# Attention steps in 64-row matmul halves, with transposes by DMA and half of the weight quantisation on GpSimd

**Profile.** One profiled execution on the slowest core, in us unless ns is written; L12 is line 12 of the kernel. 1 busy time (PEld: TensorE's weight loads), 2 busy tenths in 40 slices (PEclk: granted clock), 3 DMA queues, 4 the chain that ended last, 5 costly groups with the idle time before them and its releaser, 6 DMA issues.

```text
span 1125.6 us, 28290 instructions; the slowest of 8 cores (1120.3 to 1125.6 us)
## 1 busy us (share of the span) xinstructions
PE 1059.7 (94%) x9138; PEld 555.4 (49%) x9138; DVE 847.7 (75%) x1311; ACT 815.0 (72%) x1142; POOL 239.6 (21%) x262
## 2 busy tenths in 40 slices
PE   2799999999999999999879999899999999999998
PEld 1455565555565555555544444444444444444443
DVE  5648888898848888888616878777777777778766
ACT  3789999899999999999995666466666665557100
POOL 3400000000000000000120222343424332432684
PEclk9999999999999999999999999999999999999999
DMA  8777668676626868666662554484444544453362
GB/s 221 204 130 183 179 185 210 181 201 186 185 50 177 197 171 199 194 189 201 150 152 85 158 181 146 147 241 114 149 142 149 152 149 150 144 152 110 111 188 93
DMA packets 84059, 183.05 MB, mean 163 GB/s; under 512 B 24816, under 2 KB 28944, under 8 KB 83920
## 3 DMA queue, kind: packets, MB, share of 16 engines
q1 hardware_dynamic: 79248, 172.52, 52.4%
q0 software_dynamic: 4240, 8.69, 5.7%
q10 hardware_dynamic: 432, 0.04, 0.0%
HBM read 164.44 MB, written 25.17 MB: 168 GB/s over the span
## 4 chain that ended last, share of the span: by engine, by line
PE 78%; ACT 8%; DVE 6%; issue 5%; DMA 2%; POOL 1%; SPq 0%; DVEq 0%; ACTq 0%; POOLq 0%
PE psC L930 17%; PE psA L948 16%; PE psS L514 11%; PE psV L531 8%; ACT probs L417 6%; PE psQ L470 5%; PE psQ L461 5%; PE psQ L477 5%; PE psA L916 5%; PE psC L948 2%; DMA xhead<-x 1%; DVE amw L1095 1%; PE psQ L489 1%; PE psQ L483 1%; PE psS L445 1%
## 5 line engine op out<-in xcount | busy, mean ns | idle before, releaser
L417 ACT ACTIVATE probs<-psS 128x1024 bf16<-128x1024 f32 x512 | 497.5, 1031 | 34.3 <-PE psS L514 21.4
L930 PE MATMUL psC<-xqT,w1q_sb 128*128 128x512 bf16 x1024 | 241.0, 379 | 0.0
L948 PE MATMUL psA<-w2q_sb,hq 128*128 128x512 fp8e4 x896 | 212.6, 379 | 8.2 <-DVE hq L1121 8.1
L834 POOL TENSOR_TENSOR h_act<-h_act,shb_sb 128x512 f32<-128x512 f32 x128 | 165.6, 1298 | 228.2 <-DVE hq L1121 197.6
L531 PEld LDWEIGHTS psV<-v_sb,probs 128*128 128x128 bf16 x4096 | 179.7, 97 | 63.8 <-issue 18.2
L514 PE MATMUL psS<-qT,kroll 64*128 64x512 bf16 x1024 | 199.6, 385 | 10.9 <-ACT probs L417 9.7
L531 PE MATMUL psV<-v_sb,probs 128*128 128x65 bf16 x4096 | 200.6, 194 | 1.4 <-ACT probs L417 0.7
L930 PEld LDWEIGHTS psC<-xqT,w1q_sb 128*128 128x128 fp8e4 x1024 | 98.6, 98 | 114.8
L1079 DVE SCALAR_TENSOR_TENSOR u_sb<-psC,cws,u_sb 128x511 f32<-128x511 f32 x128 | 95.8, 749 | 76.9 <-ACT u_sb L859 56.5
L948 PEld LDWEIGHTS psA<-w2q_sb,hq 128*128 128x128 bf16 x896 | 86.9, 98 | 116.0 <-issue 13.5
L853 ACT ACTIVATE u_sb<-psC,edge,cws 128x1 f32<-128x1 f32 x96 | 33.8, 352 | 126.9 <-PE psC L930 126.9
(11 more groups left out here) (105 smaller groups left out, 994.3 us busy)
## 6 DMA issues: line engine op xcount, KB each, us to landing
strm<-w_t SPq DMA_DIRECT2D x128, 512.0 KB, 5.3
w2q_sb<-w2q_stage SPq DMA_DIRECT2D x112, 256.0 KB, 2.7
w1q_sb<-w1q_stage SPq DMA_DIRECT2D x64, 256.0 KB, 3.1
xhead<-x SPq DMA_DIRECT2D x16, 512.0 KB, 7.7
strm<-x SPq DMA_DIRECT2D x16, 512.0 KB, 5.2
xarea<-x SPq DMA_DIRECT2D x16, 512.0 KB, 5.8
res_stage<-xarea SPq DMA_DIRECT2D x16, 512.0 KB, 3.4
xarea<-res_stage SPq DMA_DIRECT2D x16, 512.0 KB, 6.0
```

The costliest lines, as they stand in the source:

```text
L417: s.activation(out=probs[:, (i % NP) * 1024:(i % NP + 1) * 1024], in_=psS[:, b * 1024:(b + 1) * 1024], func=AF.Exp, scale=0.125, bias=-B0) ...
L834: g.tensor_tensor(h_unit(r), h_unit(r), shb_unit(r), OP.mult).then_inc(sem("f_qa"), 1)
L930: mm = t.matmul(mbank(g), w1q_sb[:, o + cc * 256:o + cc * 256 + 128], xqTv[:, cc, tb * 512:tb * 512 + 512], start=(cc == 0), stop=(cc == N ...
L948: return t.matmul(gbank(k, j), hq[:, o:o + 128], w2q_sb[:, w:w + 512], start=(jc == 0), stop=(jc == NJC - 1))
```

**Timings so far.**

| what | value |
|---|---|
| median of 3 runs | 1129.85 us (1126.8 to 1131.2) |
| the profiled execution | 1127.57 us; span 1125.6 us on its slowest core |
| TensorE (PE) busy | 1059.7 us, 94% |
| VectorE (DVE) busy | 847.7 us, 75% |
| ScalarE (ACT) busy | 815.0 us, 72% |
| GpSimd (POOL) busy | 239.6 us, 21% |
| idle of ScalarE before the exponentials | 34.3 us, of it 21.4 for the scores (psS) |
| last PV matmul starts | 591.9 us |
| mean granted clock of TensorE, slowest core | 0.997 |

**Computes.**

```python
xn = layernorm(x)                                   # x: (8, 2048, 1024) f32
q, k, v = xn@wq.T + wq_b, xn@wk.T + wk_b, xn@wv.T + wv_b   # 16 heads of 64
scores = einsum('bthd,bshd->bhts', q, k) * 64**-0.5
scores = where(xn[:, :, 0] != 0, scores, -inf)      # mask over keys
attn = einsum('bhts,bshd->bthd', softmax(scores), v) @ wo.T + wo_b

def bit_linear(x, w):
    sx = 127 / clip(max(abs(x), axis=-1), 1e-5); xq = clip(round(x*sx), -128, 127) / sx
    sw = 1 / clip(mean(abs(w)), 1e-5);           wq = clip(round(w*sw), -1, 1) / sw
    return xq @ wq.T
h = silu(depthwise_conv1d(bit_linear(xn, w1), conv_w, conv_b))   # 4096 wide, 3 taps over t
out = x + attn + bit_linear(h, w2)
```

**Change tried.** Matmuls of attention are split over their 128 rows of contraction into two halves of 64 rows, which lie in different parts of the array: pieces of K, Q, V and the sum of the weights, and PV. A step has two phases around PV, and in each phase a half goes to the other bank than its partner. The context and the quantised tokens are transposed by DMA (124 and 128 blocks of 128x128) from SyncE's queue, no longer by TensorE; VectorE adds the bias of the context in place. Tokens get a buffer and a place in the order of their own. GpSimd quantises the even weight chunks in four passes, VectorE the odd ones in three. V jobs beyond the first quarter cover two token tiles. The buffer of probabilities holds seven steps instead of five, and PV's count goes up once for a group. The schedule is built from nanoseconds of TensorE per step.

```diff
-NP = 5
+NP = 7
+    n_half = {"k": 8, "q": 8, "v": 16, "m": 1}
+    half_ns = {"k": 216, "q": 216, "v": 109, "m": 60}
+    scores_ns, pv_ns = 216, 123
+    FULL = NSTEP - 4
+    for g in range(HS - 1, NSTEP):
+        if g >= FULL:
+            pv_at[g + 1].append((g, None))
+            continue
+        first = g + 1
+        if g >= NT and g % NT < 4:
+            first = g - g % NT + 4
+        pv_turn[g] = first % 2
+        for i in (first, first + 1):
+            pv_at[i].append((g, i % 2))
...
+    for ch in range(NW):
+        pool_at[("w", ch)] = pos
+        pos += 2.9
...
+    for ch in range(NW):
+        pool_at[("z", ch)] = pos
+        pos += 4.0
+    x_at = {ti: 136 + 20 * ti for ti in range(NT)}
...
+            room = limit_ns[step] - scores_ns - pv_ns * len(pv_at[step]) + 8
...
+    def place_evenly():
+        limit_ns = [925] * NSTEP
+        while True:
+            pieces, misses = place_jobs(limit_ns)
+            if not misses:
+                return pieces
+            i = max(i for i in range(HS, min(misses) + 1) if limit_ns[i] == 925)
+            limit_ns[i] = 1115
...
+        def x_transpose(ti, c):
+            q.wait_ge(sem("xq_w"), ti + 1)
+            o = (ti % 2) * 1024 + c * 128
+            q.dma_start(out=xqTv[:, c, ti * 128:(ti + 1) * 128], in_=qbuf[:, o:o + 128],
+                        transpose=True).then_inc(sem("xq_t"), 16)
+        def cn_transpose(it, j):
+            hp, o = it // NQB, (it % NQB) * 512 + j * 128
+            q.wait_ge(sem("cn_w"), 2 * (it + 1))
+            q.dma_start(out=ctxv[:, hp, o:o + 128], in_=cnv[:, it % 2, j, :],
+                        transpose=True).then_inc(sem("ct_t"), 16)
...
+        def quantise(ch):                            # GpSimd, even chunks
...
+            g.tensor_scalar(wt, wt, sc, pme[:, 2:3], OP.mult, OP.add).then_inc(sem("wz_p"), 1)
+            g.wait_ge(sem("wz_p"), 3 * n + 1)
+            g.tensor_scalar(wt, wt, pme[:, 3:4], 1.0, OP.add, OP.min).then_inc(sem("wz_p"), 1)
+            g.wait_ge(sem("wz_p"), 3 * n + 2)
+            g.tensor_scalar(wt, wt, -1.0, None, OP.max).then_inc(sem("wz_p"), 1)
+            g.wait_ge(sem("wz_p"), 3 * n + 3)
+            if ch >= 4:
+                g.wait_ge(sem(f"wqst{ch % 4}"), 16 * (ch // 4))
+            g.tensor_copy(z8[:, (ch % 4) * 1024:(ch % 4 + 1) * 1024], wt,
+                          saturate=False).then_inc(sem("wqv_p"), 1)
...
             if i >= NP:
-                s.wait_ge(sem("p_pv"), i - NP + 1)
+                s.wait_ge(sem("p_pv"), pv_done[i - NP])
...
+        def half_piece(job, half, p, last):
+            kind, a, b = job
+            ps = slot(job)
+            first = first_half[job] == (half, p)
+            if first:
+                job_ready(job)
+            rows = slice(64 * half, 64 * half + 64)
+            if kind in "kqv":
+                mm = project(job, p, rows, first, last)
...
+        def pv_mm(g, hh, qt, rows, start):
+            it, kc = divmod(g, NT)
+            o = (g % NP) * 1024 + hh * 512 + qt * 128
+            return t.matmul(psV[:, hh * 512 + qt * 65:hh * 512 + (qt + 1) * 65],
+                            probs[rows, o:o + 128], v_v[rows, kc, 2 * (it // NQB) + hh, :],
+                            start=start, stop=(kc == NT - 1), skip_group_check=True)
...
+        def pv_half(g, turn):
+            first = pv_turn[g] == turn
+            if first:
+                pv_ready(g)
+            for qt in range(4):
+                for hh in range(2):
+                    r = (hh + turn) % 2
+                    mm = pv_mm(g, hh, qt, slice(64 * r, 64 * r + 64),
+                               first and g % NT == 0 and qt == 0)
+            return mm
...
+        def piece_phase(i, phase):
+            turn = (piece_turn[i] + phase) % 2
+            pieces = step_pieces[i][phase]
+            if not pieces:
+                return
+            if written[1 - turn] is not None:
+                name, count = written[1 - turn]
+                t.wait_ge(sem(name), count)
+                written[1 - turn] = None
+            for job, half, p, last in pieces:
+                mm = half_piece(job, half, p, last)
+            if phase == 1:
+                written[turn] = ("p_s", i + 3)
+            elif pieces[-1][3]:
+                written[turn] = ("pq_pe", jidx[pieces[-1][0]] + 1)
+            else:
+                mm.then_inc(sem("pq_h"), 1)
+                written[turn] = ("pq_h", inc("pq_h"))
...
         for i in range(HS, NSTEP):
             if i + 1 < NSTEP:
                 scores(i + 1)
-            for job, p in step_pieces[i]:
-                piece(job, p)
-            for g in pv_at[i]:
-                pv(g)
-        for g in pv_at[NSTEP]:
-            pv(g)
+            piece_phase(i, 0)
+            if pv_at[i]:
+                pv_group(i)
+            piece_phase(i, 1)
+        pv_group(NSTEP)
...
+        def ctx_bias(it):
+            hp, o = it // NQB, (it % NQB) * 512
+            v.wait_ge(sem("ct_t"), 64 * (it + 1))
+            v.tensor_scalar(ctxv[:, hp, o:o + 512], ctxv[:, hp, o:o + 512], bvc[:, hp:hp + 1],
+                            None, OP.add).then_inc(sem("ctx_w"), 1)
```

More of the change, by code:

```diff
@@ L176, in _build @@
+    for i in range(HS, NSTEP + 1):
+        pv_before[i], piece_turn[i] = pv_groups, pv_groups % 2
+        pv_at[i].sort(key=lambda e: e[0])
+        pv_groups += 1 if pv_at[i] else 0
+        for g, turn in pv_at[i]:
+            pv_done[g] = pv_groups
+    earliest, latest = {}, {}
     for it in range(NIT):
         hp, s0 = it // NQB, it * NT
-        big = [("v", (2 * it + m) % NT, 1 + (2 * it + m) // NT) for m in range(2)
-               if 2 * it + m < 3 * NT]
         if hp < NHP - 1:
-            big.insert(0, ("k", hp + 1, it % NQB))
@@ L182, in _build @@
[L182 to L193, removed]
-        for step in range(HS, NSTEP):
[L195 to L222, removed]
@@ L237, in _build @@
[L237 to L250, removed]
@@ L251, in _build @@
[L251 to L259, removed]
@@ L260, in _build @@
-    assert all(done_at[("v", ti, q)] < q * 128 + ti - 1 for q in range(1, 4) for ti in range(NT))
-    step_jobs = {i: [j for j, p in step_pieces[i] if p == last_piece[j[0]]] for i in range(NSTEP)}
+            job = ("k", hp + 1, it % NQB)
+            earliest[job] = max(HS + 1, s0 - (it % NQB) * NT + 1)
+            latest[job] = (hp + 1) * 64 + 4 * (it % NQB) - 4
+        if it >= 2:
+            job = ("q", it, 0)
+            earliest[job] = max(HS + 1, s0 - 3 * NT + 1)
+            latest[job] = s0 - 4
@@ new lines, in place_evenly, with ends @@
+    def place_evenly():
+        limit_ns = [925] * NSTEP
+        while True:
+            pieces, misses = place_jobs(limit_ns)
[3 more added lines that the diff above has]
+            limit_ns[i] = 1115
+    bank = {j: n % 2 for n, j in enumerate(jobs)}
+    step_pieces = place_evenly()
+    def ends(step):
+        return [e[0] for phase in step_pieces[step] for e in phase if e[3]]
+    step_jobs = {i: ends(i) for i in range(NSTEP)}
@@ L262, in _build @@
+    done_at = {job: i for i in range(NSTEP) for job in step_jobs[i]}
+    assert done_at[("m", 0, 0)] < pool_at[("z", 0)]
+    assert all(done_at[job] <= latest[job] for job in earliest)
     for i in range(NSTEP):
@@ L269, in _build @@
     NJOB = len(jobs)
-    J_QKV = max(n for n, j in enumerate(jobs) if j[0] in "kqv") + 1
[L271 to L276, removed]
+    first_half = {}
+    for i in range(HS, NSTEP):
+        for phase in step_pieces[i]:
+            for job, half, p, last in phase:
+                first_half.setdefault(job, (half, p))
+    J_QKV = max(n for n, j in enumerate(jobs) if j[0] in "kqv") + 1
     LNG = [(0, 2), (2, 4), (4, 8), (8, 12), (12, 16)]
@@ L282, in slot, with strm_slot @@
         return psQ[:, n * 512:(n + 1) * 512]
[L284 to L288, removed]
+    items = list(pool_at)
+    def strm_slot(n):
+        b = n % 4
         return strm[:, b * 1024:(b + 1) * 1024]
+    sync_at = []
+    for n, e in enumerate(items):
+        done = pool_at[items[n - 4]] + (4.5 if items[n - 4][0] == "z" else 1) if n >= 4 else 0
+        sync_at.append((done, 0, ("load", n)))
+        if e[0] == "z":
+            sync_at.append((pool_at[e] + 4.5, 1, ("z", e[1])))
+    wqk_at = {hp: max(done_at.get(job, HS) for job in
+                      [("k", hp - 2, 3)] + [("q", 4 * (hp - 2) + m, 0) for m in range(4)]) + 2
+              for hp in range(2, NHP)}
+    pool_seq = [(pool_at[("z", ch)], 0, ch) for ch in range(0, NW, 2)]
+    pool_seq += [(wqk_at[hp], 1, hp) for hp in range(2, NHP)]
+    pool_seq.sort()
+    step_w = {i: [] for i in range(NSTEP)}
+    for ch in range(NW):
+        step_w[int(pool_at[("w", ch)])].append(ch)
+    step_z = {i: [] for i in range(NSTEP)}
+    for ch in range(1, NW, 2):
+        for part in range(3):
+            step_z[int(pool_at[("z", ch)]) + part].append((ch, part))
+    for ti in range(NT):
```

(53 more changed lines are left out.)

358 lines of the change are left out of this document (203 added, 155 removed).

**Outcome.** Slower: a run takes 14.4% more time than it did.

The changed kernel took 1294.71 us (median of 4 runs, 1288.5 to 1385.9; the one at 1385.9 had one die at a lower clock and is left out of the ratio) against 1130.53 us before: ratio 1.144, 95% interval 1.139 to 1.149. It is 164 us slower, where 51 us less was forecast. The profiled execution took 1293.77 us, with a span of 1292.2 us on its slowest core.

What follows compares the result with a forecast made beforehand. ScalarE was to bound attention at 0.92 us a step, above TensorE's 0.85; with 0.02 for waits, 0.94 against 1.05, times 502, saves about 54 us, nearly all reaching the end: 1,079 us, range 1,062 to 1,108.

Steps and rivals of the forecast that it cites:

- the sum of a step: TensorE in attention: 0.22 us scores, at most 0.34 PV, about 0.29 projections, 0.85 us in all, under ScalarE's 0.92.
- 0.02 us a step: Attention: allowance for the new waits between halves, added to ScalarE's 0.92 us a step.
- An undisturbed step gets shorter, because the turns between 64-row and 128-row work go: TensorE in attention: with everything in 64-row halves, about 0.1 us of the scores' 0.32 us goes, leaving 0.22.
- its 0.94: Attention step in us, ScalarE's 0.92 plus 0.02 for waits, against 1.05 now, over 502 steps.
- the rival that was priced: TensorE's PV: halves' weight loads don't overlap, PV 0.68 us, step 1.19, kernel 1,200 us; chance of slower overall 0.11.
- Halves in PV therefore save time: TensorE's PV in attention: at most 0.34 us a step, less if weight loads hide behind the other half.
- DMA transposes are a smaller risk: SyncE's one queue: 252 DMA transposes could delay chunk loads; no time given.
- VectorE is far from binding, since it loses 72 us of passes: VectorE: loses 32 chunks of three 0.75 us passes, 72 us, so it does not limit.
- GpSimd's slow passes are a smaller risk: GpSimd: slow passes named as a smaller risk; no time given.
- The feed-forward stage keeps its length: Stage behind attention: unchanged, so nearly all of the about 54 us saved reaches the end, some lost at seams.

**Why the prediction was wrong.**

The forecast was 1,079 us, 51 us faster; the kernel takes 1294.7 us against 1130.5, 164 us slower. The step that failed is the one from the sum of a step to the time: 0.02 us a step for everything that the change adds in waits, 502 times, 10 us in all, with the DMA transposes and GpSimd's slow passes named as risks and put at nothing. The main cause is that TensorE stands still between and within steps, and then runs at 1.2 GHz for a while. Each undisturbed step is as fast as forecast, but in attention the stops over 0.7 us between two matmuls add up to 151 to 177 us on a core (11 to 13 before), and the clock is at its low level for 147 to 160 us (0 to 7 before). Undoing parts one after another, on the chip, gives where that came from (the first two steps leave out work that the result needs):

| step | time, us | given back, us |
|---|---|---|
| the changed kernel | 1294.7 | |
| DMA transposes replaced by DMA copies | 1243.2 | 51.5 |
| GpSimd's quantisation cut from four passes to two | 1227.1 | 16.1 |
| PV in whole 128-row matmuls | 1197.6 | 29.5 |
| projections in whole matmuls, without the waits between halves | 1183.8 | 13.8 |
| VectorE normalises a block ahead of its stream tasks, bias of the context later | 1171.1 | 12.7 |
| left, against 1127.4 for the kernel before | | 43.7 |

**An undisturbed step gets shorter, because the turns between 64-row and 128-row work go: right.** The forecast read 0.1 us of the 0.32 from the scores to the next group as such a turn. Measured: 0.21 us in the changed kernel, and a step of 0.97 to 0.99 us with pieces of two projections, where 1.11 stood before; with the forecast's terms such a step is 0.22 + 0.34 + 0.45, 1.01 us (its 0.94 is a mean over all steps, held up by ScalarE). PV was put at no more than 0.34 us, less if weight loads hide behind the other half: the 16 halves take 0.33 us to the next group, the 8 whole matmuls took 0.34. The Trainium skill, the page "TensorE: Matmul & The Clock Gate", section "The mechanism", says that weight loads overlap with matmuls in flight only when their row groups differ; that twice as many loads fit into 0.33 us agrees. So the rival that was priced, loads that do not overlap, 0.68 us for PV and a step of 1.19 us, fell. (252 transposes left TensorE, not 256: the last block's four stayed.)

**Halves in PV therefore save time: wrong, and this is the term with the largest single error.** In the kernel before, with PV put off as the change does it, whole matmuls took 1134.1 us and halves 1180.2 us: the halves alone cost 46.1 us. In the changed kernel with DMA copies and a light GpSimd, putting PV back into whole matmuls gave 29.5 us, though it made the undisturbed step 0.1 us longer. The sum had only the gain. What it did not have is that halves double PV's instructions. TensorE's matmuls rise from 9,138 to 13,728, and the blocks of 16 KB in which instructions arrive from 80 to 118 for the whole kernel. With PV in halves TensorE stops 13 to 38 times a core, most often in the middle of a PV group without any semaphore, for 0.7 to 6.8 us, and goes on about 1.4 us after such a block has landed. With whole matmuls in PV it does so 0 to 3 times, also where the projections stay in halves. That it is the supply of instructions shows in where it stops: 775 of 800 stops ahead of a weight load with no semaphore before it, in the four kernels with halves, stand at the same place of a period of 256 instructions, which is what one block holds. TensorE uses up a block in 5.6 us (median) in the changed kernel and in 9.5 us before; the next one lands 4.2 to 4.3 us (median) after TensorE has entered a block, but one in twenty takes about 7 us or more. An attempt to change the number of instructions alone, with one-column matmuls added, showed nothing of this, since it slowed TensorE so much (2183.8 us) that a block lasted 15 to 26 us. What makes a block come early or late was not looked into. After a stop the clock falls: in the kernel before with halves it is low for 24 to 38 us of attention, without them for 3 to 7.

**DMA transposes are a smaller risk: wrong in size.** They cost 51.5 us against plain copies of the same blocks on the same queue with the same waits, so it is not the waits in the program but the duration that counts. One takes SyncE 1.18 us to issue, a copy 0.55 us, and there are 252 of them: about 297 us of an in-order queue that also carries every load and store of the weight stream (252 x 1.18). VectorE waits 146 us for the context's transposes, 73 us for copies. The forecast had looked at SyncE's queue as something that could delay loads. The wait came by another way: VectorE, in order, stood before the context's bias; behind it stood the normalisation; TensorE may not start the next block's PV without that. At 370 us the chain was a wait of 10.5 us on VectorE, 13.0 us on TensorE and 13.8 us on ScalarE. The distance from the sixth exponential of a block to the seventh, the place where this lands, was 1.02 us on average before, 4.07 us in the changed kernel and 2.21 us with copies.

**VectorE is far from binding, since it loses 72 us of passes: right by busy time, wrong as an argument.** It is idle for longer than before and still late, because what it waits for stands in front of what others wait for. Moving the stream tasks and the bias behind the normalisation gave 12.7 us, and brought the distance after the sixth exponential from 1.89 to 1.27 us.

**GpSimd's slow passes are a smaller risk: right in size.** A chunk takes about 9.5 us (1.43, 3.90, 2.97 and 1.16), more than the eight steps it has by 0.97 us a step. Cutting it to two passes, 4.2 us, gave 16.1 us. Beside it VectorE's passes over a chunk are longer, 0.75 us before and 1.22 to 1.23 us for two of the three now; with GpSimd cut, these two took 1.05 and 0.88 us. The Trainium skill, the page "GPSIMD Engine Reference", section "Key points", says that GpSimd shares its SBUF interfaces with VectorE and that some of VectorE's modes contend; the longer passes agree in direction, and no run here shows which mode it was.

**The feed-forward stage keeps its length: nearly right,** 534 us before and 541 after on the slowest core, 3.6 us of it a wait for the first weights.

The error in the method was to add busy times of a step and multiply by 502. What is left open are the last 44 us. The kernel without halves (but for the scores), without transposes and with two GpSimd passes, with VectorE's order mended, still has them. That they belong to the rest of the new order is argued and not shown: SyncE's queue of copies, loads and token transfers, the places of the projections, and waits such as 8.4 us of TensorE near 219 us, while SyncE held a token load back for a projection and VectorE waited 9.3 us for that load. Nor do they come from VectorE's wait for the context alone: moving the bias a query block later took that wait from 38.6 to 3.6 us and gave 8.5 us. Which of them counts was not tried.

**What to carry to other kernels.**

A faster inner step is worth what its neighbours let through: before adding up busy times, follow each engine that works in order, and ask what stands in front of the one operation that another engine needs at the start of each block. Splitting matmuls into row halves doubles TensorE's instructions. Count them, see how long one 16 KB block of them lasts (5.6 us here, 9.5 before), look for stops in the middle of a group that has no semaphore, and price the low clock that follows each stop. A DMA transpose is not a free transpose when its queue carries the stream too; its issue time times its count belongs in the sum.

**What the hardware showed that was not expected.**

- TensorE stops in the middle of straight runs of matmuls, nearly always where one 16 KB block of instructions ends (775 of 800 stops ahead of weight loads), and goes on 0.9 to 2.3 us, median 1.4, after the next block has landed: 13 to 38 times a core in attention with PV in halves, 0 to 3 times without.
- A turn between 64-row and 128-row work costs about 0.1 us: from a pair of scores to a group of 64-row matmuls 0.21 us, to one of 128 rows 0.32. Halves in PV alone, between 128-row projections and 64-row scores, only move the turn (PV 0.25 in place of 0.34 us, the group ahead of it 0.53 in place of 0.44 to 0.45).
- A DMA transpose of 128x128 bf16 from SBUF to SBUF holds SyncE's queue for 1.18 us (1.09 to 3.09), a plain copy of the same block for 0.55 us.
- Matmuls with one column of weights between matmuls with 128 columns are dear: the pair takes 0.26 to 0.29 us at the 1.2 GHz level, and the clock stayed low (mean 0.65 over the kernel) although TensorE was busy for 98% of the span.
- GpSimd's passes over 128x1024 f32 differ nearly threefold by their form, and not by the amount of work: 1.43 us for a multiply and an add, 3.90 us for an add and a minimum, 2.97 us for a maximum alone, and 3.04 us for a multiply alone (in the kernel with copies and GpSimd cut to two passes).
